# A two-branch transformer layer on eight cores: softmax normalised one step later, new orders for W1, W_out and the scratch copy of the gated product

**Profile.** How to read it: one execution, slowest core, us unless ns; L and a number is a source line. 1 busy time by engine, 2 the same in 40 slices (tenths; PEclk the granted TensorE clock), 3 DMA queues, 4 the chain that set the end, 5 groups by cost and what they waited for, 6 DMA issues and landing times.

```text
span 2441.1 us, 36162 instructions; the slowest of 8 cores (2429.6 to 2441.1 us)
## 1 busy us (share of the span) xinstructions
PE 2170.1 (89%) x11768; PEld 1002.4 (41%) x11768; DVE 1222.7 (50%) x2104; ACT 953.8 (39%) x1772; POOL 759.2 (31%) x600
## 2 busy tenths in 40 slices
PE   3988878888999799999999998978888579999998
PEld 1433334444443344444444443534444234444442
DVE  4887026787865740012323234865777652323228
ACT  3777163655543574311020112634666431020122
POOL 4112323774682364411001103237633232000100
PEclk9999998998999999999999999989899689999999
DMA  9322520000017434254531303048333425231338
GB/s 172 85 63 59 93 48 1 1 1 1 1 36 188 122 77 79 64 65 56 97 44 20 57 14 52 21 104 209 80 96 96 96 74 78 38 44 18 61 66 313
DMA packets 194770, 176.57 MB, mean 72 GB/s; under 512 B 80188, under 2 KB 153244, under 8 KB 194332
## 3 DMA queue, kind: packets, MB, share of 16 engines
q0 software_dynamic: 84368, 70.40, 19.4%
q1 hardware_dynamic: 110220, 103.85, 14.5%
HBM read 193.05 MB, written 29.36 MB: 91 GB/s over the span
## 4 chain that ended last, share of the span: by engine, by line
PE 66%; DVE 15%; issue 7%; DMA 6%; ACT 4%; POOL 1%; DVEq 0%; SPq 0%; ACTq 0%; POOLq 0%
PE PS L1606 23%; PE PS L1626 13%; PE PS L1438 7%; PE PS L1009 5%; PE PS L1041 4%; PE PS L601 3%; PE PS L996 2%; DMA VGT<-vg_scr 2%; ACT PB L1103 2%; PE PS L959 1%; DVE RMX L1257 1%; DVE QR L797 1%; PE PS L1739 1%; DVE SS L765 1%; PE PS L1401 1%
## 5 line engine op out<-in xcount | busy, mean ns | idle before, releaser
L1606 PE MATMUL PS<-NTF,W1s 128*128 128x512 bf16 x2688 | 590.5, 382 | 14.4 <-DMA W1s<-w1ag 9.3
L1674 DVE SCALAR_TENSOR_TENSOR PROD<-PS,b1a,GE 128x512 bf16<-128x512 f32 (+1 forms) x176 | 131.7, 750 | 594.3 <-PE PS L1606 443.8
L1606 PEld LDWEIGHTS PS<-NTF,W1s 128*128 128x128 bf16 x2688 | 264.1, 99 | 336.5 <-issue 27.3
L1658 ACT ACTIVATE GE<-PS,b1g 128x512 bf16<-128x512 f32 x168 | 115.3, 689 | 653.9 <-PE PS L1606 653.9
L1009 PE MATMUL PS<-QK 128*128 128x512 bf16 x1024 | 259.7, 402 | 1.3 <-ACT QK L660 1.3
L1152 DVE TENSOR_REDUCE NM<-PS 128x1 f32<-128x640 f32 (+4 forms) x256 | 177.1, 733 | 163.5 <-PE PS L965 163.5
L1094 ACT ACTIVATE PTG<-PS 128x640 bf16<-128x640 bf16 (+4 forms) x256 | 163.8, 640 | 201.1 <-PE PS L996 200.2
L1438 PE MATMUL PS<-A,WH 128*128 128x512 bf16 x1024 | 228.1, 383 | 5.8 <-ACT VT L1464 3.0
L1103 ACT ACTIVATE PB<-PS,NM 128x640 bf16<-128x640 f32 (+4 forms) x256 | 184.0, 728 | 63.6 <-DVE NM L1152 62.0
L1703 DVE TENSOR_TENSOR R<-R,PS 128x512 f32<-128x512 f32 x192 | 131.6, 686 | 151.1 <-PE PS L1626 150.3
L1626 PE MATMUL PS<-W2a,PROD 128*128 128x512 bf16 x768 | 197.6, 380 | 1.3 <-DVE R L1703 0.5
(11 more groups left out here) (169 smaller groups left out, 2966.3 us busy)
## 6 DMA issues: line engine op xcount, KB each, us to landing
W1s<-w1ag POOLq DMA_DIRECT2D x44, 512.0 KB, 6.0
VGT<-vg_scr SPq DMA_DIRECT2D x32, 512.0 KB, 5.2
XT<-x SPq DMA_DIRECT2D x16, 512.0 KB, 4.6
WH<-whag POOLq DMA_DIRECT2D x16, 512.0 KB, 7.4
R<-x SPq DMA_DIRECT2D x16, 512.0 KB, 6.3
vg_scr<-VG POOLq DMA_DIRECT2D x16, 512.0 KB, 3.3
XR<-x SPq DMA_DIRECT2D x32, 256.0 KB, 6.3
s_scr<-SO SPq DMA_DIRECT2D x32, 256.0 KB, 4.3
```

Source lines behind the costliest of these rows:

```text
L1606: mm = pe.matmul(self.bank(b), self.W1[m % 3][:, k, side * 128:(side + 1) * 128], self.NTF[:, k, c * 512:(c + 1) * 512], start=(k == 0), s ...
L1658: act.activation(self.GE[:, i % 3, :], self.bank(2 * self.pair[l][i]), AF.Gelu, bias=self.b1g[:, KH * l + m:KH * l + m + 1]).then_inc(sem[ ...
L1674: dve.scalar_tensor_tensor(self.PROD[0:rows, m - m0, c * 512:(c + 1) * 512], self.PS[0:rows, 2 * self.pair[l][i] + 1, :], self.b1a[0:rows, ...
```

**Old kernel.**

| | before |
|---|---|
| Time, median of 3 | 2450.79 us (2445.88 to 2699.23) |
| Profiled execution, its own time | 2442.59 us |
| Its span (slowest core; cores 2429.6 to 2441.1) | 2441.1 us |
| Mean granted TensorE clock, by core | 0.955 to 0.958 |
| PE busy | 2170.1 us (89%) |
| DVE busy | 1222.7 us (50%) |
| ACT busy | 953.8 us (39%) |
| POOL busy | 759.2 us (31%) |

**Computes.**

```python
xn = layernorm(x)
# branch s
n = layernorm(xn) * g + b
v, gate = split(silu(n @ W_hidden + b_hidden))            # 2 x 2048 columns
qk = silu(n @ W_qk + b_qk)                                # 2048 columns
q, k = qk * gamma[0] + beta[0], qk * gamma[1] + beta[1]
attn = softmax(einsum('bid,biD->bdD', q, k) / seq_len)    # 2048 x 2048
s = (v * sum(attn, -1)) * gate @ W_out + b_out + xn
# branch g: two layers (DEPTH = 2)
y = xn
for l in range(2):
    h = shift_token(y)                  # upper half of the channels one token later
    q, k, v = heads(h @ wqkv[l])        # 8 heads of 64
    q, k = rotary(l2norm(q) * qs[l], l2norm(k) * ks[l])
    y = y + local_attention(q, k, v, window=512) @ wo[l]
    h = layernorm(shift_token(y)) * lg[l] + lb[l]
    a, g_ = split(h @ w1[l] + b1[l])    # 2 x 2730 columns
    y = y + (a * gelu(g_)) @ w2[l] + b2[l]
out = x + s * silu(y)
```

**Modification.**

- Feed forward 0 takes W1 slice by slice (each slice over all four chunks); layer 1 keeps its order.
- `vg_scr` is laid out by token tile: the store is cut in pieces of 128 columns, the load is contiguous in each partition.
- XB of layer 0 has three buffers; its transposes come one unit later.
- Attention: VectorE normalises step j-1 in step j, transposes of step j-2 come in step j, the output product in steps with j % 4 == 2 (was 1). A similarity or W_out group is cut 4 + 12 instead of 8 + 8.
- In layer 1's attention, 28 W_out groups (were 32) are placed, the later 12 singly; two of the 28 in steps 64 and 65, behind the last scores. The last four run beside the norm, in banks 2 and 3. W1 of layer 1 is loaded after W_out group 20.
- The query-key projection of layer 0 lags five tiles (was three).

```diff
-STAT_STEPS = (31, 47, 63)
-SUM_STEPS = (7, 8, 10, 11, 12)
+STAT_STEPS = (31, 49, 63)
+SUM_STEPS = (7, 8, 11, 12, 13)
...
-        self.vg_scr = nc.dram_tensor("vg_scr", [16, 128, N], BF16).ap()
+        self.vg_scr = nc.dram_tensor("vg_scr", [NT, 128, 16, 128], BF16).ap()
...
-        self.units = [(m, c) for c in range(4) for m in range(3)]
-        self.units += [(m, c) for m in range(3, KH) for c in range(4)]
-        self.upos = {u: i for i, u in enumerate(self.units)}
+        u0 = [(m, c) for m in range(KH) for c in range(4)]
+        u1 = [(m, c) for c in range(4) for m in range(3)] + u0[12:]
+        self.units = [u0, u1]
+        self.upos = [{u: i for i, u in enumerate(us)} for us in self.units]
...
     def pe_proj(self, pe):
-        sem, lag = self.sem, 3
+        sem, lag = self.sem, 5
...
-        self.fills += [(18 + i, "o", i) for i in range(8)]
-        self.fills += [(28 + i, "s", 16 + i) for i in range(6)]
-        self.fills += [(34 + i, "o", 8 + i) for i in range(8)]
-        self.fills += [(42 + i, "s", 22 + i) for i in range(8)]
-        self.fills += [(50 + i, "o", 16 + i) for i in range(8)]
-        self.fills += [(58 + i, "s", 30 + i) for i in range(2)]
+        self.fills += [(19 + i, "o", i) for i in range(8)]
+        self.fills += [(28, "s", 16), (30, "s", 17), (32, "s", 18), (34, "s", 19)]
+        self.fills += [(35, "o", 8), (36, "o", 9), (37, "s", 20), (38, "o", 10), (39, "o", 11),
+                       (40, "s", 21), (41, "o", 12), (42, "o", 13), (43, "s", 22),
+                       (44, "o", 14), (45, "o", 15), (47, "s", 23), (49, "s", 24)]
+        self.fills += [(51, "o", 16), (52, "o", 17), (53, "s", 25), (54, "o", 18),
+                       (55, "o", 19), (56, "o", 20), (57, "o", 21), (58, "o", 22),
+                       (59, "o", 23), (64, "s", 26), (65, "s", 27)]
...
@@ pe_attn
-        for j in range(64 + 2):
+        for j in range(64 + 3):
...
             for u in range(2):
-                if 1 <= j <= 64:
-                    w, hp, it = todo[j - 1]
-                    self.pe_probs_t(pe, l, j - 1, w, it, u)
-                if l == 0 and 6 <= j < 64:
-                    self.pe_sim_group(pe, j - 6, 8 * u)
+                if 2 <= j <= 65:
+                    w, hp, it = todo[j - 2]
+                    self.pe_probs_t(pe, l, j - 2, w, it, u)
+                lo, hi = (0, 4) if u == 0 else (4, 16)
+                if l == 0 and j >= 6:
+                    self.pe_sim_group(pe, j - 6, lo, hi)
                 if kind == "s":
-                    self.pe_wout_group(pe, n, i, 8 * u)
+                    self.pe_wout_group(pe, n, i, lo, hi)
...
-            if j >= 5 and j % 4 == 1:
-                g = (j - 5) // 4
+            if j >= 6 and j % 4 == 2:
+                g = (j - 6) // 4
...
@@ act_attn (probs_ev of j - 2 instead of j - 1, both heads)
-            if 1 <= j <= 64:
-                w, hp, it = todo[j - 1]
-                self.act_probs_ev(act, l, j - 1, w, it, 0)
+            if 2 <= j <= 65:
+                w, hp, it = todo[j - 2]
+                self.act_probs_ev(act, l, j - 2, w, it, 0)
...
@@ dve_attn
             if j < 64:
                 w, hp, it = todo[j]
                 self.dve_softmax_max(dve, l, j, w, it)
+            if 1 <= j <= 64:
+                w, hp, it = todo[j - 1]
+                self.dve_softmax_norm(dve, l, j - 1, w, it)
...
-            if j < 64:
-                self.dve_softmax_norm(dve, l, j, w, it)
...
@@ pool_hidden
-                pool.dma_start(out=self.vg_scr[hp], in_=self.VG[:, hp % 2, :]
+                pool.dma_start(out=self.vg_scr[:, :, hp, :].rearrange("t p c -> p t c"),
+                               in_=self.VG[:, hp % 2, :].rearrange("p (t c) -> p t c", c=128)
...
@@ pe_hidden (and act_hidden)
-            if 11 <= i < 27:
-                self.pe_ln_t(pe, i - 11)
+            if 12 <= i < 28:
+                self.pe_ln_t(pe, i - 12)
...
@@ dve_rows_b
-        if t >= 2:
-            dve.wait_ge(sem["lt_tp"], t - 1)
+        if t >= 3:
+            dve.wait_ge(sem["lt_tp"], t - 2)
...
@@ sp_wout_in
-                     in_=self.vg_scr[:, :, t * 128:(t + 1) * 128].rearrange("k p c -> p k c")
+                     in_=self.vg_scr[t]
...
@@ pe_norm1
+        pe.wait_ge(sem["pexp"], 256)
+        self.pe_wout_tail(pe, 28)
         pe.wait_ge(sem["o_ev"], 32)
-        pe.wait_ge(sem["pexp"], 256)
         pe.wait_ge(sem["pt_ev"], 256)
-        pe.wait_ge(sem["so_ev"], 32)
+        pe.wait_ge(sem["so_ev"], 28)
         self.pe_wo(pe, 1, 12, (6, 7))
         for t in range(13, NT):
             self.pe_wo(pe, 1, t, (6, 7))
+            self.pe_wout_tail(pe, t + 16)
             self.pe_ln1_t(pe, t - 13)
```

More of the change, by code:

```diff
@@ L474, in pool_proj @@
                            ).then_inc(sem["wqk_in"], 16)
-        for t in range(NT):
-            if t >= 3:
-                self.pool_qsum(pool, t - 3, 0)
+        for t in range(NT - 5):
+            self.pool_qsum(pool, t, 0)
         pool.wait_ge(sem["qkv_mm"], 48)
@@ L488, in pool_proj @@
         pool.dma_start(out=self.G1[:], in_=h["gam1_bc"][:]).then_inc(sem["gvec_in"], 16)
-        for t in range(13, NT):
+        for t in range(NT - 5, NT):
             self.pool_qsum(pool, t, 0)
@@ L939, in sp_wout @@
             self.sp_wout_in(sp, q)
[L940 to L944, removed]
+        for q in range(27):
+            if q in (16, 24, 26):
+                self.sp_stat_shift(sp, (16, 24, 26).index(q))
+            self.sp_wout_in(sp, q + 2)
             self.sp_wout_out(sp, q)
-        for s in range(2):
-            sp.wait_ge(sem[f"sst{s}"], 16 * 16)
     def pe_scores(self, pe, l, j, w, hp, it):
@@ L1007, in pe_sim_group @@
             pe.wait_ge(sem["g_ev"], i - 1)
-        for t in range(t0, t0 + 8):
+        for t in range(t0, t1):
             mm = pe.matmul(self.bank(5 + i % 2),
@@ L1019, in pe_sim_sum @@
         pe.wait_ge(sem["qsum"], 32)
-        if c >= 1:
+        if c == 0:
+            pe.wait_ge(sem["o_ev"], 1)
+        else:
             pe.wait_ge(sem["c_done"], c)
@@ L1031, in pe_sim_sum, with wout_bank, pe_wout_group @@
         mm.then_inc(sem["sb_mm"], 1)
-    def pe_wout_group(self, pe, n, q, k0):
+    def wout_bank(self, n, q):
+        return 2 + q % 2 if n is None else 5 + n % 2
+    def pe_wout_group(self, pe, n, q, k0, k1):
         sem = self.sem
         if k0 == 0:
-            self.pe_fill_free(pe, n)
+            if n is not None:
+                self.pe_fill_free(pe, n)
+            elif q >= 29:
+                pe.wait_ge(sem["so_ev"], q - 1)
             pe.wait_ge(sem["wout_sc"], 16 * (q // 16 + 1))
             pe.wait_ge(sem[f"vgt{q % 2}"], 16 * (q // 2 + 1))
-        for k in range(k0, k0 + 8):
-            w = self.WOUT[0][:, k, :] if k < 11 else self.WOUT[1][:, k - 11, :]
-            mm = pe.matmul(self.bank(5 + n % 2), self.VGT[:, q % 2, k, :], w,
+        for k in range(k0, k1):
+            w = self.WOUT[0][:, k, :] if k < 10 else self.WOUT[1][:, k - 10, :]
+            mm = pe.matmul(self.PS[:, self.wout_bank(n, q), :], self.VGT[:, q % 2, k, :], w,
                            start=(k == 0), stop=(k == 15))
-        if k0 == 8:
+        if k1 == 16:
             mm.then_inc(sem["wout_mm"], 1)
@@ L1082, in pe_attn @@
         if l == 0:
-            for i in range(58, 64):
-                self.pe_sim_group(pe, i, 0)
-                self.pe_sim_group(pe, i, 8)
+            for i in range(61, 64):
+                self.pe_sim_group(pe, i, 0, NT)
     def act_probs_ev(self, act, l, j, w, it, u):
@@ L1117, in act_attn @@
                 self.act_exp(act, l, j, w, it, 1)
[L1118 to L1120 removed]
+            if 2 <= j <= 65:
+                w, hp, it = todo[j - 2]
+                self.act_probs_ev(act, l, j - 2, w, it, 1)
             if l == 0 and j < 6:
@@ L1124, in act_attn @@
                 self.act_lrs(act, 4 + STAT_STEPS.index(j - 1))
-            if l == 0 and j >= 13 and j % 4 == 1:
+            if l == 0 and j == 14:
+                self.act_sim_row(act, 0)
+            if l == 0 and j >= 17 and j % 4 == 1:
                 self.act_sim_row(act, (j - 13) // 4)
-            if j >= 5 and j % 4 == 1:
-                g = (j - 5) // 4
+            if j >= 6 and j % 4 == 2:
+                g = (j - 6) // 4
                 w, hp, it = todo[4 * g]
@@ L1171, in dve_attn @@
         todo = list(self.steps(l))
-        for j in range(72 if l == 0 else 66):
+        for j in range(72 if l == 0 else 67):
             if j < 64:
@@ L1588, in pe_w1_unit @@
         sem = self.sem
-        m, c = self.units[i]
+        m, c = self.units[l][i]
         I = 88 * l + i
@@ L1639, in pe_ffn @@
         for gi, (m0, m1) in enumerate(GROUPS[l]):
-            while i < 88 and self.units[i][0] < m1:
+            while i < 88 and self.units[l][i][0] < m1:
                 self.pe_w1_unit(pe, l, i)
@@ L1827, in pool_wout @@
                 for k in range(16):
```

(28 more changed lines are left out.)

44 lines of the change are left out of this document (23 added, 21 removed).

**Predicted.** The prediction took TensorE, busy 89% of the span, to bound the kernel. Its terms, -8 -6 -4 -4 -8 +3 +10, summed to -17 us; it named 2430 us as likeliest, range 2390 to 2462.

**Outcome.** The kernel needs nearly the same time, 0.48% less.

| | before | after |
|---|---|---|
| Time, median | 2450.79 us | 2435.65 us |
| Ratio to the kernel before, 95% interval | | 0.9952 (0.9934 to 0.9969) |
| Profiled execution, its own time | 2442.59 us | 2430.6 us |
| Its span, slowest core | 2441.1 us | 2429.1 us |
| Mean granted TensorE clock, by core | 0.955 to 0.958 | 0.962 to 0.967 |

The kernel is 0.5% faster. The slowest core gives the time; the mean over cores and executions is given besides, as it scatters less. For the kernel before it is 2437.2 to 2439.2 us on four chips, where it ran beside the experiments; for the changed kernel it is 2428.2 us (2425.7 to 2430.1 in five executions), so 9 us less.

A forecast was written before the change was run, and what follows sets the result against it.

The forecast's parts named there:

- Head of feed forward 0: Feed forward of layer 0: W1 taken slice by slice removes 8.3 us of waits for W1, minus 8 us.
- Attention 0: Layer 0's attention: output product leaves the gap, four matmuls cover the eviction; about 0.6 us in each of 16 periods, plus 10.
- The strongest way to the slower side: Attention of layer 0: longer gap halves the clock for longer, 2 us more per period, other gains lost, 2462 us.
- Attention 1 and the norm: Layer 1: contiguous VGT loads minus 4 us, late normalisation and six W_out groups fewer minus 8, four groups beside the norm plus 3.
- Hidden projection: Layer 0's normalisation beside it: third XB buffer and one unit more lead hide part of 21.8 us of waits, minus 6.
- Projection: Layer 0's query-key projection: two more tiles behind the last QKV tile fill the 6.34 us wait for WQKb, minus 4 us.

**Why the prediction was right or wrong.**

The measured change is 0.5%, 12 us by the ratio and 9 us in the mean over the cores; the forecast summed 17 us and named 2430 us, and 2435.65 was measured. The direction was right, and the time lies in the range. That the size came near is in good part luck: several terms were off, and the errors cancelled.

**The main cause.** The W1 order and the new scratch layout brought the gain, and the new places of the W_out groups took part of it back. With the W1 slices of feed forward 0 taken one after the other, the stretch to the first W2 matmul took 110.5 us instead of 120.3, and the same 110.5 when that order was the only edit to the kernel before; the whole kernel was then 5 us faster (2432.0 us in the mean over cores, where the kernel before had 2437.2 and the changed one 2428.2). With the old scratch layout put back in the changed kernel it lost 7 us (2435.5), with the old order of an attention step 2 (2430.2). With the W_out groups and the W1 loads of layer 1 put back it gained 6 (2422.5, one execution). These add up to 5 + 7 + 2 - 6 = 8 us, near the 9 measured. The other parts, XB and the lag of the projection, were not undone alone.

**Head of feed forward 0, forecast minus 8, measured minus 9.8.** The forecast took the waits for W1 from the trace and they went, as it said. The stage gave more, as the clock came back with it (granted 0.95 from 1020 to 1085 us before, 1.00 after, on one core). Why the kernel with this order alone was only 5 us faster stays open.

**Attention 0, forecast plus 10, measured plus 2.** This is the term that was most wrong, in its size and in what sets it. The forecast took TensorE to bound the kernel and priced two things on it over 16 periods: the output product leaving the gap (1.28 us), and four matmuls too few between the transposes. The second is real, ordinary steps went from 4.72 to 5.02 us, but with the groups cut 6 + 10 they were back at 4.72 and attention 0 took 432.5 us all the same. Six orders of the step gave 428.6 to 432.5 us. With VectorE's row work cut to an eighth of its columns it took 391.0. So the period is set by the loop from that row work over the next maxima and exponentials to the next scores. From the row work's start to those scores it is 7.67 us before and after. The late normalisation shortened one link, from a step's scores to the row work that follows them (4.73 us before in the mean, 3.76 after). The rest of the way round, from the scores that waited to those of the next period's first step, became longer (11.54 us before, 12.35 after), with the output product in the step behind the gap and the longer ordinary step. So an ordinary period went only from 23.9 to 23.8 us. What the plus 2 is made of is small: the four steps from step 16 took 25.1 us against 23.7, the first 16 took 110.8 against 108.9. As the same code gave 108.9 and 110.4 there before, and 110.8 to 113.5 after, the latter is near the scatter.

**The strongest way to the slower side** was that a longer gap would halve the clock for longer, 2 us in each period, with the gains lost, to 2462 us. By the forecast's own terms (16 periods of 2 us, and the plus 10) that way comes to about 2493 us, beyond the range it stated. It went the other way: between 420 and 700 us the granted clock rose from 0.93 to 0.98, and the gap was shorter, 1.33 us where it had been 1.93. With the groups cut 6 + 10 the gap was 1.93 us again and the clock 0.92. The Trainium skill ("TensorE: Matmul & The Clock Gate", the part on the clock gate) says that the clock follows how busy the engine has been; the traces agree, with those two gaps. The higher clock bought nothing here, because TensorE was not what attention 0 waited for.

**Attention 1 and the norm, forecast minus 9 (minus 4, minus 8, plus 3), measured 0.** From the first scores to the first W2 matmul the three stages took 455.4 us before and 455.3 after. The scratch layout was mis-sized low, 4 us for 7 to 9: with the old one put back the stages took 8.6 us more. The step order, with six W_out groups fewer, was counted at 8; the order alone is worth 2 to 5.5 us. The new places of the W_out groups, counted as a gain in the steps with 3 us given back, cost 7 together with the early W1 loads: with both in their old places the stages took 448.4 us. There, the scores took 4 us more, the stretch behind the last scores 5 us less and the norm 7.6 less. The forecast left out the two groups behind the last scores, where TensorE has nothing else to run, and undersized the four beside the norm. By the stages these parts sum to minus 7, not to 0. The same code of attention 1 gave 455.4 and 458.7 us in two executions, which covers only part of that; the parts were undone one at a time and need not add, and the rest stays open. In the means of the whole kernels, over several executions, the same parts do come near the measured sum, as said above.

**Hidden projection, forecast minus 6, measured minus 2.4.** The waits for the normalised rows XB fell from 16.6 to 14.4 us on one core and from 22.3 to 12.9 on another: a third buffer moves the wait to fewer, longer ones (four instead of ten). New waits of 3.9 and 4.4 us for VectorE's residual sums took part of it back, which the forecast did not have. It had the finely cut stores as a cost in their place; no run shows one, as the stage took 285.0 to 291.0 us with the same stores. Minus 2.4 is itself within that scatter.

**Projection, forecast minus 4, measured plus 1.** The wait for WQKb did go, but two more query-key tiles behind the last QKV tile take longer than that wait. Timelines of one core, the kernel before and the kernel after:

```profile
229.70 5.35 PE L560 MATMUL PS<-WQKV,HT 128*128 128x512 bf16 x24
258.17 3.57 PE L601 MATMUL PS<-WQKb,AR 128*128 128x512 bf16 x8 [3.97 <-DMA WQKb<-W_qk]
```

```profile
227.66 5.35 PE L562 MATMUL PS<-WQKV,HT 128*128 128x512 bf16 x24
...
258.95 1.89 PE L603 MATMUL PS<-WQKa,AT 128*128 128x512 bf16 x8 [1.26 <-ACT QK L662]
...
263.24 1.90 PE L603 MATMUL PS<-WQKb,AR 128*128 128x512 bf16 x8
```

Taking the two tiles out of the QKV stretch brought its last tile forward by only 2.0 us, as TensorE waits there for VectorE anyway (17.0 us for the normalised queries and keys before, 17.7 after). Behind it each tile takes 5.6 us, since they share one bank pair and each waits for the one before to be read. So the second half starts at 263.24 on this core, where it had started at 258.17 after a wait of 3.97. It runs at the higher clock from its start now (8 matmuls in 1.90 us, against 3.57), which gives part of that back. One tile less of lag was not tried. Over the runs this stage took 305.7 to 307.6 us with the new lag and 306.2 and 307.7 with the old, so the edit is worth nothing that can be told from zero.

**What to carry to other kernels.**

Before pricing an edit inside a loop over several engines, find the loop's recurrence (here: row work, maxima, exponentials, next scores) and ask which link the edit shortens; what the edit saves or costs elsewhere goes into the wait, as six step orders within 4 us of each other showed. Work placed "in the shadow" of a stage is free only while that engine really waits there: behind the last scores and beside the norm six groups, with the loads moved for them, cost more than between the steps. The safest term was a wait on a load, where the order of work asked for a new W1 slice with every unit and now asks with every fourth: its stage gave the whole wait back, though the kernel with it alone gained only half as much. And a stage table of one execution each can hide gains and losses of 7 us in a zero; undoing one part at a time, over several executions, brought them out.

**What the runs showed of the hardware.**

- A gap of 1.93 us in each period left the matmuls behind it at the lower clock (five in 2.27 us), one of 1.33 us did not (four in 1.02).
- Loading the same 512 KB from contiguous 4 KB pieces instead of 256-byte ones took 61,440 packets off the hardware queue (110220 to 48780) and cut the waits for it in attention 1 from 9.8 to 1.6 us on one core and from 5.8 to 3.3 on another, though the median landing time fell only from 5.2 to 4.4 us. The Trainium skill ("DMA: Bandwidth & Descriptors", Specifications) asks for transfers of at least 512 bytes for line rate; the loads agree. The stores, cut in 256-byte pieces now, show the same 84368 packets on the software queue as before and land in 4.2 us instead of 3.3. These rows are of the page of the kernel after:

```profile
q0 software_dynamic: 84368, 70.40, 19.9%
q1 hardware_dynamic: 48780, 103.85, 13.6%
...
VGT<-vg_scr SPq DMA_DIRECT2D x32, 512.0 KB, 4.4
...
vg_scr<-VG POOLq DMA_DIRECT2D x16, 512.0 KB, 4.2
```

- Behind three loads of 512 KB on the software queue, a load of 512 KB on the hardware queue took 12.1 us to land instead of about 4. With the three loads moved away the loads there took 3.7 to 4.8 us.
